# Non-local block: the output weights multiplied to the pooled g instead of to y

## The diff under test

The product W_w (g f) is regrouped as (W_w g) f. The transpose of the pooled g is replaced by a float32 matmul with the pooled g as the stationary and the 256 columns of the output weights as the moving operand; ScalarE copies its 128 x 256 result to `wg` (before: 128 x 128 to `gt`). Each `w` task now has two float32 matmuls (over the two halves of the pooled positions) in place of one. The `y` tasks, ScalarE's copies of them and the buffer `yv` are left out; nothing else in the lists changes its place.

```diff
 TAIL = [
-    ('recip', (7, 0)), ('osplit', 7), ('recip', (7, 1)), ('recip', (7, 2)), ('g', (1, 0)), ('y', (0, 0)),
+    ('recip', (7, 0)), ('osplit', 7), ('recip', (7, 1)), ('recip', (7, 2)), ('g', (1, 0)),
     ('recip', (7, 3)), ('onorm', 7), ('gpool', (1, 0)), ('osplitlo', 7), ('out', (1, 1, 1)), ('out', (1, 0, 1)),
-    ('phi', (1, 1)), ('philo', (1, 1)), ('w', (0, 0, 0)), ('xhi', (1, 1)), ('y', (0, 1)), ('w', (0, 1, 0)),
-    ('gT', (1, 0)), ('xlo', (1, 1)), ('f', (1, 0)), ('f', (1, 1)), ('w', (0, 0, 1)), ('probs', (1, 0)), ('f', (1, 2)),
+    ('phi', (1, 1)), ('philo', (1, 1)), ('w', (0, 0, 0)), ('xhi', (1, 1)), ('w', (0, 1, 0)),
+    ('wg', (1, 0)), ('xlo', (1, 1)), ('f', (1, 0)), ('f', (1, 1)), ('w', (0, 0, 1)), ('probs', (1, 0)), ('f', (1, 2)),
     ('probs', (1, 1)), ('f', (1, 3)), ('probs', (1, 2)), ('w', (0, 1, 1)), ('pT', (1, 0, 0)), ('pT', (1, 1, 0)),
-    ('g', (1, 1)), ('pT', (1, 0, 1)), ('pT', (1, 1, 1)), ('probs', (1, 3)), ('gpool', (1, 1)), ('gT', (1, 1)),
-    ('y', (1, 0)), ('xbn', (1, 0)), ('y', (1, 1)), ('w', (1, 0, 0)), ('w', (1, 1, 0)), ('w', (1, 0, 1)),
+    ('g', (1, 1)), ('pT', (1, 0, 1)), ('pT', (1, 1, 1)), ('probs', (1, 3)), ('gpool', (1, 1)), ('wg', (1, 1)),
+    ('xbn', (1, 0)), ('w', (1, 0, 0)), ('w', (1, 1, 0)), ('w', (1, 0, 1)),
     ('xbn', (1, 1)), ('w', (1, 1, 1)),
 ]
...
# ScalarE
-                elif kind == "gT":
+                elif kind == "wg":
                     b, n = arg
                     wait_made(act, t)
-                    nc.scalar.activation(gt[:, b, n, :], w[:, 0:CI], ACT.Copy).then_inc(freed["act"], 1)
+                    nc.scalar.activation(wg[:, b, n, :], w[:, 0:C], ACT.Copy).then_inc(freed["act"], 1)
...
-                elif kind == "y":
-                    b, n = arg
-                    wait_made(act, t)
-                    if b:
-                        wait_all_made(act, "w", *[(b - 1, mo, n) for mo in range(CC)])
-                    nc.scalar.activation(yv[:, cols(n)], w, ACT.Copy).then_inc(freed["act"], 1)
...
# TensorE
-                elif kind == "gT":
+                elif kind == "wg":
                     pe.wait_ge(g_ready, x_parts_count(*arg))
-                    last = nc.tensor.transpose(w[:, 0:KH], gx[:], ident[:])
+                    pe.wait_ge(ww_loaded, 16)
+                    last = nc.tensor.matmul(w[:, 0:C], gx[:], ww[:], start=True, stop=True)
...
-                elif kind == "y":
-                    b, n = arg
-                    for kc in range(NH):
-                        wait_freed(pe, of["gT", (b, kc)])
-                        wait_freed(pe, of["pT", (b, kc, n)])
-                        last = nc.tensor.matmul(w, gt[:, b, kc, :], pt[:, CC * b + kc, cols(n)], start=(kc == 0),
-                                                stop=(kc == NH - 1))
                 elif kind == "w":
                     b, mo, n = arg
-                    pe.wait_ge(ww_loaded, 16)
-                    wait_freed(pe, of["y", (b, n)])
-                    last = nc.tensor.matmul(w, ww[:, cols(mo, P)], yv[:, cols(n)], start=True, stop=True)
+                    for kc in range(NH):
+                        wait_freed(pe, of["wg", (b, kc)])
+                        wait_freed(pe, of["pT", (b, kc, n)])
+                        last = nc.tensor.matmul(w, wg[:, b, kc, cols(mo, P)], pt[:, CC * b + kc, cols(n)],
+                                                start=(kc == 0), stop=(kc == NH - 1))
```

More of the change, by code:

```diff
@@ L138 @@
         (15, 'max', (7, 7, 1)), (19, 'shift', 7), (19, 'osplit', 5), (20, 'g', (0, 1)), (21, 'f', (0, 0)),
-        (22, 'acc', 6), (23, 'gT', (0, 0)), (23, 'gpool', (0, 1)),
+        (22, 'acc', 6), (23, 'wg', (0, 0)), (23, 'gpool', (0, 1)),
     ],
@@ L146 @@
         (15, 'values', 57), (16, 'pT', (0, 0, 0)), (16, 'xbn', (0, 1)), (16, 'values', 58), (18, 'pT', (0, 1, 0)),
-        (18, 'values', 59), (18, 'values', 60), (18, 'probs', (0, 3)), (19, 'gT', (0, 1)), (19, 'out', (1, 0, 0)),
+        (18, 'values', 59), (18, 'values', 60), (18, 'probs', (0, 3)), (19, 'wg', (0, 1)), (19, 'out', (1, 0, 0)),
         (20, 'xhi', (1, 0)), (20, 'out', (1, 1, 0)), (22, 'xlo', (1, 0)), (22, 'phi', (1, 0)), (23, 'pT', (0, 0, 1)),
@@ L184, in plan @@
     freed_by = {"gmean": "dve", "q": "dve", "k": "dve", "v": "act", "max": "dve", "shift": "dve",
-                "den": "act", "out": "dve", "fold": "dve", "g": "dve", "gT": "act", "f": "act", "pT": "act", "y": "act", "w": "dve"}
+                "den": "act", "out": "dve", "fold": "dve", "g": "dve", "wg": "act", "f": "act", "pT": "act", "w": "dve"}
     tasks = []
@@ L291, in program @@
         gx = sb("gx", [P, KH])
-        gt = sb("gt", [P, B, NH, CI])
+        wg = sb("wg", [P, B, NH, C])
         fmax = sb("fmax", [P, B, TILES])
@@ L295, in program @@
         frec = sb("frec", [P, B, TILES])
-        yv = sb("yv", [P, N])
         oh, ol = hh, hl
@@ L875, in take @@
                         k = x_parts_count(b, n) - 2
-                        wait_made(dve, of["gT", (k // NH, k % NH)])
+                        wait_made(dve, of["wg", (k // NH, k % NH)])
                     nc.vector.tensor_reduce(gx[:], pooled(ps[:, t["bank"], :]), axis=AX.XY,
```

## The program it belongs to

```python
g_x = maxpool2(g_w @ x + g_b)                    # Ci = 128 channels, 256 pooled positions
phi = maxpool2(x)                                # 256 channels, 256 pooled positions
f = softmax(theta.T @ phi)                       # 1024 x 256
y = f @ g_x.T                                    # 1024 x Ci
W_y = W_w @ y.T + W_b                            # 256 channels, 1024 positions
out = (W_y - bn_mean) * (bn_gamma * rsqrt(bn_var + 1e-5)) + bn_beta + x
```

## Baseline

| what | before |
|---|---|
| median of 3 runs | 271.75 us |
| profiled execution, its own time | 272.1 us |
| span of its profile | 270.3 us |
| PE busy | 259.6 us (96%) |
| DVE busy | 182.8 us (68%) |
| ACT busy | 147.5 us (55%) |
| POOL busy | 178.1 us (66%) |
| granted clock of TensorE | full speed in all 40 slices |

### One profiled run, no edit

How to read it: one execution, slowest core, us unless ns; L and a number is a source line. 1 busy time by engine, 2 the same in 40 slices (tenths; PEclk the granted TensorE clock), 3 DMA queues, 4 the chain that set the end, 5 groups by cost and what they waited for, 6 DMA issues and landing times.

```text
span 270.3 us, 3607 instructions
## 1 busy us (share of the span) xinstructions
PE 259.6 (96%) x1178; PEld 163.3 (60%) x1178; DVE 182.8 (68%) x307; ACT 147.5 (55%) x226; POOL 178.1 (66%) x103
## 2 busy tenths in 40 slices
PE   5898999999999999999999999999999999989995
PEld 5786676554583765563855556565647664646861
DVE  3797989978794777635669739795493160486934
ACT  2555356357873783433649266354535798723462
POOL 8201916755699979435997799999989989800000
PEclk9999999999999999999999999999999999999999
DMA  7706001301001050000004010000000000000314
GB/s 212 294 0 159 0 9 31 80 1 39 1 3 39 1 119 0 0 0 4 0 0 102 15 42 0 0 4 0 0 0 3 0 0 2 0 0 1 120 39 155
DMA packets 5201, 9.97 MB, mean 37 GB/s; under 512 B 896, under 2 KB 1088, under 8 KB 5184
## 3 DMA queue, kind: packets, MB, share of 16 engines
q1 hardware_dynamic: 5040, 9.74, 12.6%
q10 hardware_dynamic: 144, 0.01, 0.0%
HBM read 3.42 MB, written 2.10 MB: 20 GB/s over the span
## 4 chain that ended last, share of the span: by engine, by line
PE 86%; DVE 9%; DMA 2%; issue 1%; ACT 1%; SPq 0%
PE ps L1088 21%; PE ps L1072 11%; PE ps L991 10%; PE ps L1073 10%; PE ps L925 8%; PE ps L927 7%; PE ps L926 7%; DVE mx L809 5%; PE ps L1002 3%; PE ps L1049 3%; PE ps L1055 3%; PE ps L936 2%; DVE khl L802 2%; DMA xs<-x 2%; PE ps L1043 1%; DVE q L802 1%
## 5 line engine op out<-in xcount | busy, mean ns | idle before, releaser
L498 POOL TENSOR_TENSOR esum<-esum,ex 128x1024 f32<-128x1024 f32 x47 | 112.2, 2388 | 13.5 <-ACT ex L691 9.8
L809 DVE TENSOR_REDUCE mx<-ps 128x1 f32<-128x512 f32 x128 | 82.9, 682 | 38.3 <-PE ps L991 37.1
L691 ACT ACTIVATE ex<-ps 128x1024 f32<-128x1024 f32 x64 | 65.2, 1024 | 45.3 <-PE ps L1073 44.3
L1088 PE MATMUL ps<-ex,vt 128*64 128x512 f32 x256 | 60.3, 601 | 0.0
L1072 PE MATMUL ps<-qhh,khl 128*128 128x512 f32 x128 | 52.4, 410 | 0.1
L1073 PE MATMUL ps<-q,k 128*128 128x512 f32 x128 | 50.2, 393 | 0.0
L991 PE MATMUL ps<-khl,qhh 128*128 128x512 f32 (+1 forms) x128 | 46.8, 414 | 0.6 <-DVE q L802 0.3
L1088 PEld LDWEIGHTS ps<-ex,vt 128*64 128x64 f32 x256 | 16.4, 136 | 31.5 <-issue 28.7
L1072 PEld LDWEIGHTS ps<-qhh,khl 128*128 128x128 f32 x128 | 24.0, 188 | 17.7 <-issue 11.4
L991 PEld LDWEIGHTS ps<-khl,qhh 128*128 128x128 f32 (+1 forms) x128 | 22.9, 187 | 16.4 <-DVE mx L809 7.1
L824 DVE RECIPROCAL rden<-rden 128x128 f32<-128x128 f32 x32 | 29.1, 932 | 4.2 <-ACT rden L611 3.8
(11 more groups left out here) (137 smaller groups left out, 366.6 us busy)
## 6 DMA issues: line engine op xcount, KB each, us to landing
xs<-x SPq DMA_DIRECT2D x8, 256.0 KB, 5.0
qhh<-qhh SPq DMA_DIRECT2D x16, 128.0 KB, 2.3
k<-khl SPq DMA_DIRECT2D x8, 256.0 KB, 3.8
out<-xs SPq DMA_DIRECT2D x8, 256.0 KB, 2.0
wraw<-w_all SPq DMA_DIRECT2D x1, 640.0 KB, 7.5
wraw<-w_all SPq DMA_DIRECT2D x1, 512.0 KB, 5.6
q<-stage SPq DMA_DIRECT2D x16, 2.0 KB
ww<-ww_all SPq DMA_DIRECT2D x1, 128.0 KB, 7.0
```

The lines of the kernel that those rows point to most:

```text
L498: nc.gpsimd.tensor_tensor(e, a, ex[:, g % EXP_BUFS, :], ALU.add).then_inc(summed, 1)
L691: nc.scalar.activation(ex[:, g % EXP_BUFS, :], flat[:, cols(g % 2, 2 * HALF)], ACT.Exp, scale=SCALE).then_inc(exp_done, 1)
L809: nc.vector.tensor_reduce(mx[:, u % 2, j, n:n + 1], w, axis=AX.X, op=ALU.max).then_inc(freed["dve"], 1)
L1088: last = nc.tensor.matmul(ps[half(h), ACC, :], vt[:, p // 2, t, c:c + HC], ex[:, g % EXP_BUFS, cols(h)], start=(t == 0), stop=(t == TILES ...
```

## On the chip

Slower: a run takes 1.1% more time than it did.

The changed kernel takes 274.81 us (median of 19 runs, 273.72 to 276.84), the kernel before 272.14 us beside it (median of 19, 270.89 to 274.1). The ratio is 1.0111, 95% interval 1.0088 to 1.0133: slower by 2.4 to 3.6 us.

The account below looks back on a forecast made before the run. TensorE was taken to bound the kernel where the change acts. The terms 1.7 + 1.3 + 0.1 - 0.2 = 2.9 us, of which the loop might swallow some tenths, gave 274.5 us, range 273.3 to 275.6 us.

Parts of the forecast that it names:

- placement: Before the output product of image 1: without y TensorE idles about 1.7 us, its work returning in image 0's w tasks.
- The larger matmul: Matmul replacing each transpose: about 0.43 us against 0.11, 0.32 us each, 1.3 us for four, two in loop, two in tail.
- The way to the other side: Loop hides its two larger matmuls, split wait shrinks, w tasks fill the hole, fewer ScalarE copies: near 271 us; no separate chance.

## Looking back

### Why the prediction was right

**The main cause, shown.** The loss has two parts. The larger is placement: y of the first half of image 0 had filled 1.72 us in which TensorE would otherwise wait for VectorE to normalise and split the attention output, and the regrouping deleted just that task while its work came back later inside the w tasks. The changed kernel's profile has a wait of 1.8 us there, ended by VectorE's split. With one w task moved into that place and two others moved up behind it, the same kernel went from a ratio of 1.0111 (1.0088 to 1.0133) to 1.0036 (1.0006 to 1.0066), from a median of 274.81 to 273.31 us, and its last stage, from the last exponential to the end, from 38.96 to 37.18 us. The kernel before, with nothing regrouped and only that y task moved behind the first output product, grew by 1.67 us in its last stage.

**The larger matmul, shown.** The second part, 1.1 to 1.5 us by the differences that follow, is the product of the pooled g and the output weights, which took the place of a transpose four times. The forecast set 0.32 us for each matmul of 256 columns. The tail's two measured 0.43 against 0.11 and 0.67 against 0.30 us in the chains, 0.32 and 0.37. For the two in the loop the forecast allowed that the loop might swallow some tenths; it did not: the three profiled kernels with the product (the changed one, and its versions with the gap filled by the w task or by useless matmuls) have loops, from the first to the last exponential, of 193.47 to 193.69 us, the five with the transpose 192.93 to 193.03, so 0.4 to 0.8 us for two. With the gap filled and the transpose back, the multiplication by the output weights left out, the ratio was 1.0017 (0.9993 to 1.0041), and loop and last stage took what they took before (193.03 and 36.69 us against 192.99 and 36.75).

**No matmul work saved.** The forecast counted 32 instructions of 0.43 us before and after in the y and w tasks. The changed kernel's profile has 32, in four pieces of its chain of 3.43, 1.72, 1.72 and 6.88 us, together 13.75. A plain float32 matmul of 512 columns is two such instructions, 0.86 us, where an fp32r pass takes 0.23: a factor of 3.7. The Trainium skill, page "FP8 and Floating Point Precision", section "TensorE Precision Notes", says that true FP32 takes four passes through the array; the factor of 3.7 is near that.

**The small terms, each off by over 0.2 us.** The forecast added 0.1 us of waiting for the copied `wg` and took off 0.2 us because the last store would land sooner. Both signs missed. The last tasks on TensorE became shorter, 6.88 us against 3.59 + 3.45 = 7.04: 16 instructions of 0.43 us with nothing over. And the end came 2.45 us after the end of VectorE's last addition (272.6 less 270.15), before 2.42 (270.3 less 267.88), so the stores gained nothing. The two errors cancel by luck: -0.1 us was forecast in all, -0.16 and +0.03 found.

**The sum.** 2.9 us were forecast. The stages show 0.53 + 2.21 = 2.74 us, the median 2.67, the ratio 3.0. The way to the other side, w tasks pulled ahead into the hole, could not come by itself: each engine walks a fixed list, and the w tasks stand behind the product that waits.

**Not in the forecast, and open: the clock.** In one profiled execution, of the kernel with the transpose put back and the multiplication left out, the granted clock after the 1.8 us gap was 0.58 over 3 us, and the product behind it took 1.6 us longer. The Trainium skill, page "TensorE: Matmul & The Clock Gate", section "What's actually happening", says that activity releases a throttle whose two states are 1.2 and 2.4 GHz; the passes of 0.43 and 0.23 us agree with two levels. That the gap brought the fall is not shown. Two other profiled executions had the same gap idle and kept the full clock behind it. In the kernel before with only y moved, the clock was 0.73 from 20 to 25 us, when TensorE had been busy without a break since 15 us. The kernel before, without a gap, also runs below the full clock: 16 runs of a group of 23 had a mean granted clock of 0.992 to 0.994, and 9 of 19 runs of the changed kernel 0.986 to 0.994. Nor does that mean order the times: 13 of those 16 took 270.93 to 271.71 us, less than the 272.43 to 272.78 of its runs at 0.999 or 1.0. With seven useless matmuls put into the gap of the changed kernel the ratio was 1.0077 (1.0048 to 1.0106) instead of 1.0111 (1.0088 to 1.0133). The difference is 0.9 us, of which 0.2 us is a shorter last stage, and the intervals overlap. So what falls of the clock add to the changed kernel on average, if anything, stays open.

### What to carry to other kernels

When an algebraic regrouping deletes a task, ask what else the task did: in a static order on an engine that is busy 96% of the time, a task may stand where it stands because another engine is not ready yet, and its time is then not freed but emptied. Count the passes before and after, and put the work that grew into the place of the work that went, one place at a time, so that each later wait stays covered. And read the difference by stage, from marks that both traces share: here the start-up differed by up to 2.5 us between profiles (40.12 to 42.65), nearly as much as the effect that was looked for.

### What the runs showed that was not expected

- The granted clock fell at two places. Between 20 and 30 us it fell in three of the eight profiles: to 0.73 with y moved, to 0.66 with the gap filled and the transpose back, to 0.62 and 0.70 with y moved and useless matmuls in the gap. Once it fell behind the gap (0.58). The loops of the first three began at 42.65, 40.88 and 40.74 us, against 40.56 before, where the clock was full: a low clock there does not by itself make the loop late, since in the last two the first passes of that stretch also started earlier (20.46 and 19.98 us, against 21.53 before and 22.16 with y moved).
- The output product started sooner after VectorE's split when the gap ahead of it had been filled with useless matmuls: 0.04 us of issue against 0.25 and 0.28. The last stage was 0.2 us shorter both times (38.76 against 38.96, 38.22 against 38.42).
